# Rotary cosine product in the local-attention stages: added by VectorE from SBUF in place of a diagonal matmul on TensorE

### What is the reference?

```python
def l2norm(t):
    return t / jnp.clip(jnp.linalg.norm(t, axis=-1, keepdims=True), 1e-12)
def rotate_half(x):
    x1, x2 = jnp.split(x, 2, axis=-1)
    return jnp.concatenate([-x2, x1], axis=-1)
...
def _layer(x, wqkv, qs, ksc, wo, lg, lb, w1, b1, w2, b2):
    h = shift_token(x)
    q, k, v = jnp.split(h @ wqkv, 3, axis=-1)      # 8 heads of 64
    q = l2norm(q) * qs
    k = l2norm(k) * ksc
    q = q * cos * scale + rotate_half(q) * sin * scale
    k = k * cos / scale + rotate_half(k) * sin / scale
    o = local_attention(q, k, v)                    # window 512
    x = x + o @ wo
    ...                                             # layer norm, GEGLU
    return x
...
x = _layernorm(x + _L0_attn_ref(x, ...))            # full causal attention
x = _layernorm(x + _L0_ffn_ref(x, ...))             # two times _layer
```

### Which lines change?

In a piece `T`, the matmul with `dks` is taken out, and `dks` with it. TensorE makes only the rotated sine product. VectorE adds to it, in one scalar_tensor_tensor, the cosine product times the learned scale, read from `uw` in SBUF, and writes the sum to a new float32 tile `rot` in SBUF; the product with `rs` then reads `rot` in place of PSUM. VectorE waits for its own write of `rot`. The layout plan is told of the halved number of matmuls.

```diff
     def matmuls(self, ev):
         n = self.per_bank(ev[1])
-        return {"R": 8 * n, "N": n, "T": 2 * n, "V": 8, "O": 4 * n}[ev[0]]
+        return {"R": 8 * n, "N": n, "T": n, "V": 8, "O": 4 * n}[ev[0]]
...
-        dks = sb("dks", [128, 256], BF16)
+        rot = sb("rot", [128, 512], F32)
...
                     elif ev[0] == "T":
                         if j == 0:
                             pe.wait_ge(uwd, TNUM[ev] + 1)
-                        i, what = chunks(ev)[j // 2], j % 2
+                        i = chunks(ev)[j]
                         kq = 0 if ev[2] == "k" else 128
-                        wt = dks[:, kq:kq + 128] if what == 0 else \
-                            B.P2s[:, l * 256 + kq:l * 256 + kq + 128]
-                        mm = pe.matmul(bank[:, cols(ev, i)], wt,
-                                       uw[TNUM[ev] % 2][:, what, cols(ev, i)],
-                                       start=(what == 0), stop=(what == 1))
+                        mm = pe.matmul(bank[:, cols(ev, i)],
+                                       B.P2s[:, l * 256 + kq:l * 256 + kq + 128],
+                                       uw[TNUM[ev] % 2][:, 1, cols(ev, i)], start=True, stop=True)
...
-                v.tensor_scalar_mul(out=dks[:, 0:128], in0=B.ident, scalar1=B.pcol(l, PV_KS))
-                v.tensor_scalar_mul(out=dks[:, 128:256], in0=B.ident, scalar1=B.pcol(l, PV_QS))
...
                         if k > 1:
                             v.wait_ge(aux_d, AUX[TAUX[k - 2]] + 1)
+                            v.wait_ge(outd, k - 1)
...
                         v.wait_ge(aux_d, AUX[ev] + 1)
+                        if k > 0:
+                            v.wait_ge(outd, k)
+                        src, sc = both(rot[:], ev), both(rs[:], ev)
+                        v.scalar_tensor_tensor(out=src, in0=both(uw[k % 2][:, 0, :], ev),
+                                               scalar=B.pcol(l, PV_KS if kq == "k" else PV_QS),
+                                               in1=both(abank(ev), ev), op0=ALU.mult,
+                                               op1=ALU.add).then_inc(rotd, 1)
+                        v.wait_ge(rotd, k + 1)
                         v.wait_ge(rsd, k + 1)
-                        src, sc = both(abank(ev), ev), both(rs[:], ev)
                         if kq == "q":
                             v.tensor_mul(out=Qr[p % 2][:, c0:c1, 0:w], in0=src,
                                          in1=sc).then_inc(outd, 1)
```

More of the change, by code:

```diff
@@ L1573, in stage_local @@
     wo_ld = B.sem(f"lo{l}_wo_loaded")
+    rotd = B.sem(f"lo{l}_rotated")
     def order_of(evs, kind):
```

### What did one profiled run look like?

How to read it: one execution, slowest core, us unless ns; L and a number is a source line. 1 busy time by engine, 2 the same in 40 slices (tenths; PEclk the granted TensorE clock), 3 DMA queues, 4 the chain that set the end, 5 groups by cost and what they waited for, 6 DMA issues and landing times. The chain is left out here.

```text
span 2728.8 us, 47534 instructions; the slowest of 8 cores (2688.9 to 2728.8 us)
## 1 busy us (share of the span) xinstructions
PE 2497.2 (92%) x15284; PEld 1317.5 (48%) x15284; DVE 1440.6 (53%) x2706; ACT 1214.1 (44%) x1889; POOL 431.1 (16%) x549
## 2 busy tenths in 40 slices
PE   6899989999885999789999999999987999999996
PEld 2433434333543666445555555466653555555542
DVE  1435544345354777486344433477766843444377
ACT  1446666777682787642111111168774411111142
POOL 3001111111011010333111011201023411111021
PEclk9999999999897999889999999999998999999997
DMA  9132343233337400310221122010032036322013
GB/s 153 41 98 69 91 98 87 57 88 72 96 80 166 113 24 13 61 33 1 36 36 28 19 39 47 6 28 10 13 52 47 1 61 103 61 47 39 1 52 104
DMA packets 112723, 155.02 MB, mean 57 GB/s; under 512 B 10670, under 2 KB 82784, under 8 KB 112356
## 3 DMA queue, kind: packets, MB, share of 16 engines
q0 software_dynamic: 66304, 92.85, 19.8%
q1 hardware_dynamic: 45140, 58.03, 7.2%
q10 hardware_dynamic: 1040, 1.06, 0.2%
HBM read 183.73 MB, written 34.40 MB: 80 GB/s over the span
## 5 line engine op out<-in xcount | busy, mean ns | idle before, releaser
L2329 ACT ACTIVATE EF_gl<-psAll,pvc 128x427 bf16<-128x427 f32 (+1 forms) x264 | 163.3, 618 | 911.1 <-PE psAll L2271 891.8
L1017 ACT ACTIVATE EA_ex<-psAll 128x1024 bf16<-128x1024 f32 (+4 forms) x600 | 447.0, 767 | 230.9 <-PE psAll L913 107.0
L2423 DVE SCALAR_TENSOR_TENSOR EF_h<-psAll,pvc,EF_gl 128x427 bf16<-128x427 f32 (+1 forms) x264 | 175.0, 663 | 568.0 <-ACT EF_gl L2329 547.0
L2399 DVE TENSOR_TENSOR EX<-EX,psAll 128x427 f32<-128x427 f32 x480 | 262.3, 591 | 7.4 <-PE psAll L2247 7.4
L2267 PE MATMUL psAll<-EXB,EWA 128*128 128x427 bf16 x1056 | 216.9, 349 | 21.1 <-DVE EXB L2406 14.4
L2247 PE MATMUL psAll<-EF_h,EF_WB 128*128 128x427 bf16 (+1 forms) x1056 | 233.1, 351 | 2.0 <-DVE EF_h L2423 2.0
L1865 ACT ACTIVATE EL_ex<-psAll,bias_l 128x1024 bf16<-128x1024 f32 (+3 forms) x240 | 207.8, 890 | 41.2 <-PE psAll L1800 41.0
L2271 PE MATMUL psAll<-EXB,EWA 128*128 128x427 bf16 x1056 | 215.8, 347 | 0.0
L2247 PE MATMUL psAll<-EF_h,EWA 128*128 128x427 bf16 x1056 | 214.5, 345 | 0.0
L2267 PE MATMUL psAll<-EXB,EF_WB 128*128 128x427 bf16 (+1 forms) x1056 | 213.5, 345 | 0.0
L932 PE MATMUL psAll<-EA_ex,EA_V 128*65 128x512 bf16 (+4 forms) x600 | 194.6, 325 | 6.1 <-DVE EA_na L1036 6.1
(11 more groups left out here) (187 smaller groups left out, 3634.9 us busy)
## 6 DMA issues: line engine op xcount, KB each, us to landing
EWA<-w POOLq DMA_DIRECT2D x54, 256.0 KB, 8.3
EX<-x0spill POOLq DMA_DIRECT2D x6, 1708.0 KB, 13.2
y<-EX SPq DMA_DIRECT2D x12, 854.0 KB, 4.3
EF_WB<-w POOLq DMA_DIRECT2D x36, 256.0 KB, 8.0
EA_lr<-rspill POOLq DMA_DIRECT2D x16, 512.0 KB, 4.8
x0spill<-EA_lr POOLq DMA_DIRECT2D x16, 512.0 KB, 5.5
EA_xr<-xk SPq DMA_DIRECT2D x24, 256.0 KB, 3.2
EA_rd<-denspill SPq DMA_DIRECT2D x48, 128.0 KB, 3.1
```

Source lines behind the costliest of these rows:

```text
L1017: a.activation(out=ex[n % NEX][:, :, lo:w], in_=B.ps[:, 2 * (n % 2):2 * (n % 2) + 2, lo:w], func=AF.Exp, scale=0.125).then_inc(exp_d, 1)
L2329: a.activation(out=gl[n % 2][0:cw, 0:w], in_=gate, func=AF.Gelu, bias=B.pcol(l, PV_B1G, c0 // 128)[rows, :]).then_inc(gelu, 1)
L2399: v.tensor_add(out=xs, in0=xs, in1=src).then_inc(rsd, 1)
L2423: v.scalar_tensor_tensor(out=h2[i % 2][0:cw, k, 0:w], in0=B.bank(n % 2)[0:cw, 0:w], scalar=B.pcol(l, PV_B1A, c0 // 128)[0:cw, :], in1=gl[n ...
```

### How fast was the old version?

| | us |
|---|---|
| median of 3 runs | 2731.41 |
| lowest, highest | 2730.35, 2760.83 |
| profiled execution | 2730.59 |
| span of the profiled core (core 6, even role) | 2728.8 |
| spans of the even cores | 2721.7 to 2728.8 |
| spans of the odd cores | 2688.9 to 2691.9 |

### Did it help?

Slower: a run takes 0.98% more time than it did.

| | before | after |
|---|---|---|
| median of 4 runs, us | 2732.47 | 2764.06 |
| lowest, us | 2730.35 | 2760.16 |
| ratio after to before | | 1.0098, 95% interval 1.0068 to 1.0128 |
| slowest core's span in the profiled execution, us | 2728.8 (core 6) | 2758.7 (core 2) |
| core 6, us | 2728.8 | 2753.0 |

The account below looks back on a forecast made before the run. TensorE was taken to bound the local stages' steady part. -17.6 us for matmuls, +26 for stalls and +3 at stage beginnings and ends gave +11 us, about 2743 us, 8 times in 10 between 2717 and 2775 us.

Parts of the forecast that it names:

- TensorE bounds the steady part, and what leaves it comes off the end: Local stages: TensorE busy 39.85 of 40 us; removing 160 diagonal matmuls at 0.11 us saves 17.6 us at most.
- The cost of the sum for VectorE: Each of 88 pieces: 0.75 us for 512 columns, some 0.1 us own-write wait, product unchanged; 75 us in all.
- Stalls of some 26 us in the steady tiles and 3 us at the beginnings and ends: TensorE stalls on perhaps half of 88 pieces at 0.5 to 0.7 us, plus 3 us at latency-bound stage beginnings and ends.
- VectorE's ordered list: VectorE works in order, so masks, value normalising, raw copies and bank releases may each come up to 0.8 us later.
- VectorE's idle time did not swallow the new work: Rival: VectorE's remaining idle time absorbs the sum, removed matmuls come off nearly whole, about 2716 us; no separate chance given.
- The low clock: Rival: a TensorE with gaps may be granted the low clock, adding tens of microseconds; no separate chance given.
- The odd cores: Claim that the odd cores have some 38 us to spare and don't set the end.

### Why was the prediction right in its sign and too small in its size?

The kernel is slower by 1.0% (27 us) because of the new sum on VectorE. With the sum added to the kernel before, its diagonal matmuls and the order of its work kept, the time is already 1.0118 times that of before (1.008 to 1.0157), as slow as the changed kernel at 1.0098 (1.0068 to 1.0128). On core 6 the two local stages take 590.0 us before, 619.6 with the sum alone, 610.3 with the sum and without the matmuls in the old order of the lists, and 609.8 in the changed kernel. So the 19.8 us of growth are +29.6 for the sum, -9.3 for the matmuls and -0.5 for the order. On average over the four even cores the growth is 23.4 us: +29.5, -5.8 and -0.3. The price of the sum is the same either way, the gain of the matmuls is smaller than core 6 alone shows.

**TensorE bounds the steady part, and what leaves it comes off the end: half right.** It was busy 39.85 of 40 us at a granted clock of 1.00. But the removal of all 160 matmuls, with no sum in their place and the order of before, took only 6.2 us off the stages (6.1 on average over the four even cores), and 9.3 us where the sum is there (5.8 on average). This is the term that was mis-sized: the forecast took it at 17.6 us. The spacing of 0.11 us was right; what failed is the step from TensorE's time to the end. An engine that is busy 99% of the time may have other chains right behind it: without the matmuls it stood idle 9.2 us more, 3.3 of them for the squares from VectorE and most of the rest for ScalarE's norms.

**The cost of the sum for VectorE: right.** It was taken at 0.75 us for 512 columns, with 0.1 us for the wait on its own write, 0.85 us in all, and the product unchanged. In the steady part of the changed kernel the sum takes 0.74 us, the product 0.69 as before, and VectorE stands idle 0.17 us between the two, 0.91 us in all; all three are seen at once here, in the timeline of the changed kernel:

```profile
1001.92 0.74 DVE L1923 SCALAR_TENSOR_TENSOR EL_rot<-EL_uw,pvc,psAll 128x512 f32<-128x512 bf16 x1
...
1002.83 0.69 DVE L1934 TENSOR_TENSOR EL_K<-EL_rot,EL_rs 128x512 bf16<-128x512 f32 x1 [0.17 <-DVE EL_rot L1923]
```

The Trainium skill, "VectorE: DVE Perf Modes", section "The DRAIN you can't avoid", says that a semaphore on each of a row of copies costs nothing extra. This pair is another case, since the second operation waits for the completion of the first: the trace shows 0.17 us of idle time between the two.

**Stalls of some 26 us in the steady tiles and 3 us at the beginnings and ends: right in the total, wrong in the place.** Adding the new operation alone made the stages 29.6 us longer against 29 forecast. Of these, 13.5 lie in the twelve steady tiles, 11.9 in the beginnings and 4.2 at the ends: half of what was forecast for the one and five times that for the other, so the good total is luck. In a beginning TensorE has no scores or values to work on, and stands before the products outright. The same raw matmuls at the start of the first stage, before and after:

```profile
863.78 1.92 PE L1756 MATMUL psAll<-EXB,EWA 128*128 128x256 bf16 x16 [0.26 <-DVE EL_K L1929]
```

```profile
867.07 1.92 PE L1757 MATMUL psAll<-EXB,EWA 128*128 128x256 bf16 x16 [1.18 <-DVE EL_K L1934]
```

They wait for a K product to free a bank, 0.26 us before and 1.18 after. The difference of 0.92 us is the sum and the wait for it.

**How the work is delayed: by VectorE's ordered list, as argued, and by the bank.** VectorE isn't full: it is busy 32.70 of 40 us, 82% where 88% was forecast. The forecast added some 6 us to every 40. Its own 0.85 us in each of the four pieces of a 26 us tile make 5.2, and without the wait, which isn't busy time, the measured 0.74 us in a tile of 26.85 make 4.4. TensorE waits for particular products. The plainest case is the Q that the next scores need, here with the sum and the old order of the lists, where ScalarE's norm is there in time:

```profile
1017.78 0.74 DVE L1923 SCALAR_TENSOR_TENSOR EL_rot<-EL_uw,pvc,psAll 128x512 f32<-128x512 bf16 x1
...
1018.70 0.69 DVE L1930 TENSOR_TENSOR EL_Q<-EL_rot,EL_rs 128x512 bf16<-128x512 f32 x1 [0.17 <-DVE EL_rot L1923]
...
1019.64 0.40 PE L1799 MATMUL psAll<-EL_Q,EL_K 64*128 64x256 bf16 x4 [0.78 <-DVE EL_Q L1930]
```

Over both stages the scores wait 12.3 us for Q in this kernel, and 0.7 us with the same order and no sum:

```profile
L1799 PE MATMUL psAll<-EL_Q,EL_K 64*128 64x256 bf16 (+3 forms) x880 | 82.6, 259 | 20.3 <-DVE EL_Q L1930 12.3 <-ACT EL_ex L1864 7.1
```

```profile
L1799 PE MATMUL psAll<-EL_Q,EL_K 64*128 64x256 bf16 (+3 forms) x880 | 82.7, 259 | 8.3 <-ACT EL_ex L1864 6.8 <-DVE EL_Q L1925 0.7
```

With the old order of the lists and the matmuls out, the sum costs 26.5 us of stage time on core 6 (583.8 to 610.3), and 29.8 on average over the four even cores. Cut to 64 of its 512 columns it costs 8.5 on core 6, so 18.0 us hang on its width. With the PSUM bank freed at the sum, and not at the product, it costs 14.4; so 12.1 us run through the longer hold of the bank, mostly outside the steady tiles. The two overlap, since a narrower sum also frees the bank sooner. With the bank freed, 0.88 us per tile remain; that they are the time of the sum in VectorE's ordered list fits the waits of the scores, but no run separates that time from the wait on its own write. The Trainium skill, "PSUM — Partial Sum Buffer", section "Engine vs sequencer instructions", calls the queues of these engines strictly first in, first out; the trace agrees: with the sum left out and ScalarE's norm one place later, VectorE stood idle 1.04 us at the Q product, though the matmuls of an addition into `X` further down its list had ended about 0.5 us before the product began (951.09 and 951.58 us), and TensorE stood idle 1.07 us behind it.

**What the prediction didn't see: the plan moved ScalarE's norm.** Told of half the matmuls in a piece, the planner put the norm of the first Q piece behind one more exponential of 1.1 us, in every middle tile. With the matmuls out and no sum, the kernel then takes 1.0024 times the time of before, and 0.9958 times with the old order. With the sum present the order makes no difference (1.0098 and 1.0102; stages 609.8 and 610.3). Late Q's from ScalarE and from VectorE hide each other: in the changed kernel the sum runs while the norm isn't there yet, and of the 1.04 us some 0.39 are left as idle time:

```profile
1008.66 0.69 DVE L1930 TENSOR_TENSOR EL_Q<-EL_rot,EL_rs 128x512 bf16<-128x512 f32 x1 [0.39 <-ACT EL_rs L1856]
```

**The rivals.** VectorE's idle time did not swallow the new work: 2716 us was the time given for that, 2764 was measured. The low clock didn't come: the changed kernel's steady stretch has a granted clock of 1.00, and over the whole of core 6 it is 0.966, against 0.965 before. The odd cores ended at 2703 to 2717 us and didn't set the time. The forecast of 2743 us with a range to 2775 held the result; it forecast 11 us more and got 27. Of the missing 16, 11.8 are the matmuls (17.6 credited, 5.8 given on average over the four even cores); some 4 lie outside the local stages' growth of 23.4 us, in the choice of the slowest core or in stages that the change doesn't touch, and aren't explained further.

What stays open: how the wait on its own write and the 0.27 us of a 64-column sum share the 8.5 us. No run took the wait away. In the changed kernel the product reads what the sum writes and needs it; with the sum added to the kernel before nothing reads it, and there it could have been left out.

### What carries over to other kernels?

Before work is moved off an engine that is busy 99% of the time, ask what it waits for next: here 17.6 us of removed matmuls gave back about 6 us, and 0.9 us more in each of 88 pieces on an engine busy only 73% of the time cost about 30. Read such differences on several cores: here the stages of one and the same kernel differed by up to 8 us between cores with the same work, the steady tiles by at most 0.06. An operation added between an accumulator and its consumer delays the consumer, the release of the bank and all that stands behind it in the list, so the price is paid in three places, also where a pipeline fills: 11.9 of 29.6 us fell on the two beginnings. Where a planner orders the work by modelled costs, compare the order of every engine's list before and after an edit: one swapped entry per tile was worth 13.6 us here when nothing hid it.

### What did the runs show that was not expected?

One ScalarE norm placed behind one exponential made each steady tile 1.13 us longer (25.58 to 26.71), almost exactly the 1.10 us that the exponential takes, though ScalarE was busy only 93.93 of 120 us. Two delays on the same product don't add: with the sum present the same swap costs 0.19 us per tile (26.66 to 26.85).
